# Places of their own for three iterations in the step plan of a two-attention kernel

## The chip, the cores and the metric

The kernel runs on one core of one Trainium2 chip. The metric is the device time of one execution in microseconds; lower is better. The engines are TensorE (PE), VectorE (DVE), ScalarE (ACT), GpSimd (POOL) and SyncE (SP), which here issues most DMAs.

## What is computed

Input x has 2 batches of 1024 tokens of 128 features. After a layer norm, two attentions and a mixture of experts are computed from it:

```python
xn = _layernorm(x, axis=-1)
x = x + _L0_attn_ref(xn, ...) + _L0_ffn_ref(xn, ...)
# _L0_attn_ref: 16 heads of 8; q and k are normalised to length 1
scores = g_scale * jnp.einsum('bhqd,bhkd->bhqk', q, k)      # cosine attention, no mask
# _L0_ffn_ref: attention (16 query heads, 4 key heads, rotary, causal), then top-2 of 4 experts
scores = jnp.where(causal, scores, -jnp.inf)
attn = jax.nn.softmax(scores, axis=-1)
x = x + _attention(_rmsnorm(x, g1), wq, wk, wv, wo)
x = x + _moe(_rmsnorm(x, g2), gate, w1, w2, w3)
```

## The kernel before

The kernel has a first part (norm, projections; to about 54 us), a loop over both attentions (to about 492 us), and the experts.

The loop has 8 iterations: batch (2) times group of four heads (4). An iteration has 52 **score steps** (`ALL_STEPS`, lines 53 to 60): steps 0 to 31 are cosine attention (two halves of 512 queries, 8 key tiles, two head pairs), steps 32 to 51 causal attention. In a step TensorE makes the scores of a key tile for a head pair (L1363) in two neighbouring PSUM banks, and ScalarE takes their Exp into SBUF (L773). The Exp is 1024 columns wide, but 768 in four causal steps and 512 in two. The probabilities have four buffers, one for each **value unit**. A value unit (28 an iteration, `UNITS`) multiplies one key tile's probabilities with the values (L1382) for all four heads, and adds up in bank 7; the causal units on the diagonal wait for GpSimd's mask (L649). Behind the last unit of a half VectorE transposes the sums (L1042) and divides. The Exp of a unit's first step waits until the unit four before it is done.

Beside these, **jobs** run on TensorE and are emptied by VectorE, in the same order on both:

- `max`: 18 an iteration. TensorE fills two banks with causal scores (L1300), VectorE takes the row maxima (L939, or L935 with the mask). Behind the last one VectorE makes the shift (L1024 to L1032).
- `neg_max`: the maxima are transposed (L1330), copied, and laid under the queries by four DMAs; causal step 32 waits for them.
- `rope` and `cos`: two each for every next iteration, transposes of its queries and keys (L1320, L1316), copied by VectorE (L996) and laid out by SP's DMAs. They are first needed by its first max job and by its step 0.
- `att` and `wo`: two each, in the last iteration: transposes of batch 0's causal attention (L1324) and its output projection (L1327); behind a projection VectorE adds, squares and sums, and behind the second ScalarE takes a root once the last Exp is done.

Where units and jobs stand is written in tables of numbers. `UNIT_STEPS` gives the step of each unit, `MAX_PLACES` that of each max job as (step, place): a negative step lies in the iteration before, place 0 is before the units of that step, place 1 behind them. Before the change, units stand at the same steps in all iterations. Maxima of iteration 0 have `FIRST_MAX_STEPS`, and in `max_place` iteration 1 has its first ten at `EARLY_STEPS` of iteration 0.

A planner (lines 146 to 195) walks the order and gives out the seven banks 0 to 6 by the step at which it supposes them free. Its output, not its estimate of time, goes into the program: for each step and each fill the bank, and how many Exps and how many reads by VectorE must be done before TensorE may write.

```python
READ_AFTER = {"scores": (2.0, 2.0), "max": (1.2, 2.0)}
    if kind == "scores":
        banks = min(((bank, bank + 1) for bank in range(6)), key=_later)
    else:
        banks = sorted(sorted(FREE_AT, key=lambda bank: (FREE_AT[bank], bank))[:len(after)])
    for bank, steps in zip(banks, after):
        FREE_AT[bank] = at + steps
```

TensorE's loop (lines 1420 to 1428) is: scores of step n, jobs of place 0, units, jobs of place 1. In the loop ScalarE does Exps only, in the order of steps, apart from the last chunk's halves in steps 2 to 6.

Of the kernel before, what the change touches and what calls it, by code (L numbers as in the profile page):

```python
# [86 lines left out]
for _n, _step in enumerate(UNIT_STEP):
    UNITS_AT.setdefault(_step, []).append(_n)  # L90
# [16 lines left out]


def max_place(it, n):

    if it == 0:
        return FIRST_MAX_STEPS[n], 0
    if it == 1 and n < EARLY:
        return EARLY_STEPS[n] - STEPS, 0
    step, place = MAX_PLACES[n]
    return (max(step, n - EARLY), place) if it == 1 else (step, place)
# [1435 lines left out]
```

How the kernel before makes its waits and increments, by code:

```python
            def lay_out_cos(it):  # L450
                sp.wait_ge(aux_read, fills_through("cos", it, 1))
                if it >= 2:
                    sp.wait_ge(scores_ready, (it - 2) * STEPS + COS_STEPS)
                signal = cos_laid[it % 2]
                if it == 1:
                    sp.wait_ge(rows_cleared, 6)
                for h in range(GROUP):
                    first = h % 2 * HEAD_ROWS
                    lay_out_key(signal, k_cos_t[it % 2][:, h // 2, :], first, parts_t["cos"],
                                COS_GROUP_COLS + h * HALF_COLS)
                    for i in range(2):
                        copy_rows(signal, q_cos_t[it % 2][:, h // 2, :], first + i * HALF_COLS, parts_t["cos"],
                                  h * HALF_COLS, HALF_COLS)
# [1 line left out]
            def lay_out_rope(it):  # L466
                sp.wait_ge(aux_read, fills_through("rope", it, 1))
                if it >= 2:
                    sp.wait_ge(scores_ready, (it - 1) * STEPS)
                if it < 2:
                    sp.wait_ge(rows_cleared, 2 * it + 2)
                for i in range(2):
                    lay_out_key(rope_laid[it % 2], k_causal_t[it % 2], i * HEAD_ROWS, parts_t["rope"], COS_GROUP_COLS)
                lay_out_queries(rope_laid[it % 2], q_causal_t[it % 2], parts_t["rope"])
# [8 lines left out]
            def move_cosine(b):  # L483
                sp.wait_ge(attention_normalised, 4 * GROUPS * (b + 1) - 2)
                move_attention(cos_by_token[b], att_cos[b], att_q[b][COS], slice(0, SEQ_TILES))
```

## Time and profile before

| | us |
|---|---|
| median of 3 runs | 640.7 (639.13 to 643.86) |
| profiled execution | 640.34 |
| its span, first to last instruction | 638.6 |
| mean granted TensorE clock | 0.991 |
| TensorE / ScalarE / VectorE / GpSimd busy in the span | 595.2 / 456.6 / 379.1 / 106.3 |

The profiled execution's own time and its span lie 1.7 us apart. Busy times are unions of intervals in the records; matmuls are pipelined and their ends modelled, so TensorE's busy share is high where it streams little. In a timeline "x15" means 15 instructions in a row without a notable gap, and the square brackets say how long the engine idled before a row and what ended that. One value unit shows as 8 matmul records (two for each head), one score step of 512 queries as 2.

### The profile page before, as it was taken

The page shows a single profiled execution, that of the slowest core. Times are in us where ns is not written, and L with a number is a line of the kernel's source. Part 1 is how long each engine was busy: PE and PEld are TensorE (multiplying, and loading weights), DVE is VectorE, ACT ScalarE, POOL GpSimd, SP SyncE. Part 2 cuts the span into 40 slices and gives each one's busy share as a digit, 9 for nine tenths or more (in the row PEclk, how much of TensorE's full clock was granted, in tenths as well). Part 3 has the DMA queues.
Part 4 walks back from the last instruction along what each step waited for, and adds up shares of the span by engine and source line. Part 5 has one row for each costly group of instructions (what it writes and reads, how often), then busy time and mean ns, then how long its engine had stood idle before and what let it go on. Part 6 is the DMA issues. An engine that isn't in the chain of part 4 may idle for free.

```text
span 638.6 us, 11779 instructions
## 1 busy us (share of the span) xinstructions
PE 595.2 (93%) x4094; PEld 276.3 (43%) x4094; DVE 379.1 (59%) x1094; ACT 456.6 (71%) x531; POOL 106.3 (17%) x257
## 2 busy tenths in 40 slices
PE   6879978999999999999999999999897999999996
PEld 5655323333433333343343343334332566666664
DVE  5799787556477467657646746646631384543433
ACT  1549767898998998999999899898878533422221
POOL 5387002100400210210240030021012210000000
PEclk8989999999999999999999999999999899999999
DMA  4003113212221330442326223030002100000000
GB/s 93 1 1 51 20 31 58 36 27 42 34 47 19 51 50 4 73 65 48 58 31 179 36 34 51 12 60 1 1 8 40 24 1 17 1 16 1 17 1 16
DMA packets 35304, 21.63 MB, mean 34 GB/s; under 512 B 24496, under 2 KB 31920, under 8 KB 35248
## 3 DMA queue, kind: packets, MB, share of 16 engines
...
q10 hardware_dynamic: 2400, 0.30, 0.3%
...
## 4 chain that ended last, share of the span: by engine, by line
PE 72%; ACT 13%; DVE 10%; issue 4%; DMA 1%; SPq 0%; DVEq 0%; ACTq 0%
PE ps L1382 26%; PE ps L1363 18%; ACT probs L773 12%; PE ps L1469 7%; PE ps L1454 6%; PE ps L1455 6%; PE ps L1300 5%; DVE masked_scores L935 1%; PE ps L1316 1%; DVE parts_cos L923 1%; PE ps L1320 1%; DVE parts_rope L917 1%; DVE xn L873 1%; DVE probs L1236 1%; DMA x_tok<-in_x 1%
## 5 line engine op out<-in xcount | busy, mean ns | idle before, releaser
L773 ACT ACTIVATE probs<-ps 128x1024 f32<-128x1024 f32 (+2 forms) x416 | 384.9, 993 | 51.7 <-PE ps L1363 47.2
L935 DVE CUSTOM_DVE_ANT_0 masked_scores<-ps,mask_q 128x384 bf16<-128x384 f32 (+3 forms) x256 | 111.6, 487 | 41.6 <-PE ps L1300 41.2
L1382 PE MATMUL ps<-probs,v_cos_pad 128*32 128x512 f32 x1024 | 134.7, 604 | 0.3
L1363 PE MATMUL ps<-q_cos_t,k_cos_t 64*128 64x512 f32 x512 | 113.7, 462 | 4.7 <-ACT probs L773 2.3
L649 POOL TENSOR_SCALAR_AFFINE_SELECT probs<-probs 128x512 f32<-128x512 f32 x64 | 40.3, 641 | 375.1 <-ACT probs L773 375.1
L939 DVE TENSOR_REDUCE neg_piece<-ps 128x1 f32<-128x512 f32 x128 | 82.3, 685 | 33.8 <-PE ps L1300 33.6
L1363 PEld LDWEIGHTS ps<-q_cos_t,k_cos_t 64*128 64x128 f32 x512 | 47.3, 184 | 109.8 <-ACT probs L773 96.3
L820 ACT ACTIVATE probs<-ps 128x512 f32<-128x512 f32 x48 | 28.6, 596 | 82.2 <-PE ps L1455 74.6
L1382 PE MATMUL ps<-probs,v_causal_pad 128*32 128x512 f32 (+3 forms) x768 | 76.8, 494 | 0.3
L1236 DVE TENSOR_TENSOR probs<-probs,ps 128x512 f32<-128x512 f32 x48 | 33.0, 687 | 65.0 <-ACT probs L820 60.5
L1363 PE MATMUL ps<-q_causal_t,k_causal_t 64*128 64x512 f32 (+3 forms) x384 | 64.0, 399 | 7.2 <-ACT probs L773 4.9
L1300 PE MATMUL ps<-k_causal_t,q_causal_t 33*128 33x512 f32 (+3 forms) x384 | 62.8, 362 | 8.4 <-ACT probs L773 4.5
L1363 PEld LDWEIGHTS ps<-q_causal_t,k_causal_t 64*128 64x128 f32 x384 | 31.9, 184 | 65.1 <-ACT probs L773 59.5
L1454 PE MATMUL ps<-probs,parts_cos 128*128 128x512 f32 x96 | 50.4, 607 | 0.2
L1455 PE MATMUL ps<-probs,parts_cos 128*128 128x512 f32 x96 | 49.4, 596 | 0.0
L1469 PEld LDWEIGHTS ps<-parts_rope,probs 128*128 128x128 f32 x384 | 44.6, 192 | 10.0 <-DVE probs L1236 9.5
L1469 PE MATMUL ps<-parts_rope,probs 128*128 128x128 f32 x384 | 45.8, 276 | 1.8 <-DVE probs L1236 1.7
L1300 PEld LDWEIGHTS ps<-k_causal_t,q_causal_t 33*128 33x128 f32 x384 | 35.1, 186 | 23.7 <-ACT probs L773 20.5
L1042 DVE STREAM_TRANSPOSE sums_q<-ps 128x512 f32<-128x512 f32 x32 | 22.9, 716 | 32.7 <-PE ps L1382 31.8
L1382 PEld LDWEIGHTS ps<-probs,v_cos_pad 128*32 128x32 f32 x1024 | 21.4, 108 | 36.1 <-issue 30.8
L1382 PEld LDWEIGHTS ps<-probs,v_causal_pad 128*32 128x32 f32 x768 | 18.1, 108 | 25.8 <-issue 18.0
L1455 PEld LDWEIGHTS ps<-probs,parts_cos 128*128 128x128 f32 x96 | 18.5, 193 | 23.5 <-issue 23.5
(150 smaller groups left out, 426.0 us busy)
## 6 DMA issues: line engine op xcount, KB each, us to landing
...
```

Source lines behind the costliest of these rows:

```text
L649: pool.affine_select(out=triangle, in_=triangle, compare_op=ALU.is_ge, fill=0.0, base=0, pattern=[[0, GROUP], [1, P]], channel_multiplier= ...
L773: act.activation(step_probs(n), step_scores(n), ACT.Exp).then_inc(probs_ready, 1)
L820: act.activation(gated[k % 2], ps[:, k % 2, :], ACT.Silu).then_inc(experts_done["silus"], 1)
L935: ins = dve.tensor_tensor_reduce(out=masked_scores[:, head % 2, at:at + keys], in0=scores, in1=mask_q[:, BANK - keys:BANK], scale=-1.0, sc ...
L939: ins = dve.tensor_reduce(to, scores, AX.X, ALU.max, negate=True)
L1236: dve.tensor_tensor(hidden[e % 2][:, h, :], gated[k % 2], ps[:, 2 + k % 2, :], ALU.mult)\
L1300: ins = pe.matmul(aux(m + i)[:, at - keys:at], rounded(q_causal_t[it % 2][rows, pair, t * P:(t + 1) * P]), rounded(k_causal_t[it % 2][rows ...
L1363: ins = pe.matmul(slot(n)[:, i, at:at + width], rounded(keys[:, j * P:(j + 1) * P]), rounded(queries[:, q0:q0 + width]), start=True, stop= ...
L1382: ins = pe.matmul(acc[32 * h:32 * h + 32, lo:], v, unit_probs(n)[:, h, lo:], start=j == 0, stop=True, skip_group_check=True)
L1454: pe.matmul(ps[:, k % 2, :], w_1[:, e, h * P:(h + 1) * P], tokens, start=True, stop=True)
L1455: pe.matmul(ps[:, 2 + k % 2, :], w_3[:, e, h * P:(h + 1) * P], tokens, start=True, stop=True)\
L1469: ins = pe.matmul(ps[:, 4 + e % 2, t * DIM:(t + 1) * DIM], hidden[e % 2][:, h, t * P:(t + 1) * P], w_2[:, e * HT + h, :], start=h == 0, st ...
```

## The change

Units get steps of their own in iterations 0, 1 and 7 (`OWN_UNIT_STEPS`), max jobs and the maxima's transpose too (`OWN_MAX_PLACES`, `OWN_NEG_MAX_PLACES`). The rope and cos jobs that iteration 0 does for iteration 1 move, and so do the attention and projection jobs of iteration 7. `max_place` and its tables are gone. The order of instructions on each engine follows, and so do the planner's banks and waits. What is computed stays.

```diff
-UNIT_STEP = [it * STEPS + step for it in range(ITERS) for step in UNIT_STEPS]
+OWN_UNIT_STEPS = {
+    0: (6, 7, 12, 12, 14, 17, 19, 20, 22, 23, 24, 26, 29, 29, 31, 34, 36, 38, 41, 41, 43, 45, 47, 50, 51, 53, 55, 55),
+    1: (5, 9, 11, 13, 15, 16, 18, 19, 22, 22, 24, 26, 28, 30, 32, 34, 36, 39, 42, 42, 44, 44, 47, 49, 51, 53, 54, 55),
+    ITERS - 1: (5, 7, 9, 11, 15, 16, 18, 20, 22, 24, 25, 27, 29, 31, 31, 33, 36, 40, 40, 40, 44, 45, 47, 49, 53, 53, 54, 57),
+}
+UNIT_STEP = [it * STEPS + step for it in range(ITERS) for step in OWN_UNIT_STEPS.get(it, UNIT_STEPS)]
...
-NEG_MAX_PLACE = (25, 0)
+OWN_MAX_PLACES = {
+    0: ((6, 0), (7, 0), (7, 0), (8, 1), (9, 0), (11, 0), (12, 0), (12, 0), (12, 1), (15, 0), (16, 1), (18, 1), (19, 1), (19, 1), (22, 0), (23, 0), (23, 1), (24, 1)),
+    1: ((-22, 1), (-21, 1), (-19, 1), (-17, 1), (-15, 1), (-12, 0), (-10, 0), (-8, 0), (-3, 1), (-2, 1), (0, 0), (2, 1), (4, 1), (6, 0), (7, 0), (10, 0), (16, 0), (16, 1)),
+    ITERS - 1: ((-25, 1), (-23, 1), (-20, 0), (-19, 1), (-16, 0), (-13, 0), (-12, 0), (-11, 0), (-9, 0), (-7, 1), (0, 1), (2, 1), (5, 0), (6, 1), (8, 1), (10, 0), (12, 0), (15, 1)),
+}
+NEG_MAX_PLACE, OWN_NEG_MAX_PLACES = (25, 0), {0: (27, 1), 1: (25, 0), ITERS - 1: (22, 0)}
...
-FIRST_MAX_STEPS = (6, 7, 8, 10, 11, 13, 14, 16, 17, 18, 19, 20, 21, 22, 23, 25, 26, 27)
-FIRST_NEG_MAX_PLACE, FIRST_ROPE_PLACES, FIRST_COS_PLACES = (29, 0), ((12, 0), (15, 0)), ((30, 0), (31, 1))
-EARLY, EARLY_STEPS = 10, (30, 32, 34, 36, 38, 40, 42, 44, 47, 49)
+FIRST_ROPE_PLACES, FIRST_COS_PLACES = ((4, 0), (16, 1)), ((4, 1), (29, 0))
+ATTENTION_PLACES, OUTPUT_PLACES = ((34, 0), (38, 1)), ((42, 1), (52, 0))
...
-        out += [(base + 3, 0, ("att", it, 0)), (base + 4, 0, ("att", it, 1)), (base + 28, 0, ("wo", it, 0)), (base + 32, 0, ("wo", it, 1))]
+        for kind, places in (("att", ATTENTION_PLACES), ("wo", OUTPUT_PLACES)):
+            out += [(base + step, place, (kind, it, n)) for n, (step, place) in enumerate(places)]
```

The new file is one line shorter above the engines' code, so L1363 (scores) is L1362 there, L1382 (units) L1381, L1300 (max fills) L1299, L1327 (projection) L1326.

Three places of TensorE's order. First iteration 0, from the max job of step 11 on: L1300 fills for maxima, L1382 is a unit, L1363 a step's scores, L1320 a rope transpose. Before:

```order
L1300 MATMUL ps<-k_causal_t0,q_causal_t0 128x512 x2
L1382 MATMUL ps<-probs,v_cos_pad 32x512 x4
L1363 MATMUL ps<-q_cos_t0,k_cos_t0 128x512 x2
L1320 MATMUL ps<-ident,parts_rope 80x128 x4
L1363 MATMUL ps<-q_cos_t0,k_cos_t0 128x512 x2
L1300 MATMUL ps<-k_causal_t0,q_causal_t0 128x512 x2
L1382 MATMUL ps<-probs,v_cos_pad 32x512 x4
```

Now, from the same step on:

```order
L1299 MATMUL ps<-k_causal_t0,q_causal_t0 128x512 x2
L1362 MATMUL ps<-q_cos_t0,k_cos_t0 128x512 x2
L1299 MATMUL ps<-k_causal_t0,q_causal_t0 128x512 x4
L1381 MATMUL ps<-probs,v_cos_pad 32x512 x8
L1299 MATMUL ps<-k_causal_t0,q_causal_t0 128x128 x2
L1299 MATMUL ps<-k_causal_t0,q_causal_t0 128x384 x2
L1362 MATMUL ps<-q_cos_t0,k_cos_t0 128x512 x4
L1381 MATMUL ps<-probs,v_cos_pad 32x512 x4
```

Between the scores of steps 12 and 13 there are now three max jobs (the sixth, seventh and eighth, counted from 0) and two units, where one rope transpose stood.

Second, iteration 6 from the causal unit of 384 columns (step 39) on; L1300 or L1299 are here the maxima of iteration 7. Before:

```order
L1382 MATMUL ps<-probs,v_causal_pad0 32x384 x4
L1363 MATMUL ps<-q_causal_t0,k_causal_t0 128x512 x6
L1382 MATMUL ps<-probs,v_causal_pad0 32x256 x4
L1382 MATMUL ps<-probs,v_causal_pad0 32x128 x4
L1363 MATMUL ps<-q_causal_t0,k_causal_t0 128x512 x4
L1382 MATMUL ps<-probs,v_causal_pad0 32x512 x8
```

Now:

```order
L1299 MATMUL ps<-k_causal_t1,q_causal_t1 128x512 x2
L1381 MATMUL ps<-probs,v_causal_pad0 32x384 x4
L1362 MATMUL ps<-q_causal_t0,k_causal_t0 128x512 x2
L1299 MATMUL ps<-k_causal_t1,q_causal_t1 128x512 x2
L1362 MATMUL ps<-q_causal_t0,k_causal_t0 128x512 x2
L1299 MATMUL ps<-k_causal_t1,q_causal_t1 128x512 x2
L1362 MATMUL ps<-q_causal_t0,k_causal_t0 128x512 x2
L1381 MATMUL ps<-probs,v_causal_pad0 32x256 x4
L1381 MATMUL ps<-probs,v_causal_pad0 32x128 x4
L1362 MATMUL ps<-q_causal_t0,k_causal_t0 128x512 x2
L1299 MATMUL ps<-k_causal_t1,q_causal_t1 128x128 x2
L1299 MATMUL ps<-k_causal_t1,q_causal_t1 128x384 x2
```

Max jobs have come between scores that followed each other; the units kept their steps.

Third, iteration 7 around step 32; L1327 or L1326 is the output projection, L1323 an attention transpose. Before:

```order
L1382 MATMUL ps<-probs,v_cos_pad 32x512 x4
L1363 MATMUL ps<-q_cos_t1,k_cos_t1 128x512 x2
L1363 MATMUL ps<-q_causal_t1,k_causal_t1 128x512 x2
L1327 MATMUL ps<-w_o,parts_rope 128x128 x4
L1382 MATMUL ps<-probs,v_cos_pad 32x512 x4
L1363 MATMUL ps<-q_causal_t1,k_causal_t1 128x512 x2
L1363 MATMUL ps<-q_causal_t1,k_causal_t1 128x384 x2
```

Now:

```order
L1362 MATMUL ps<-q_cos_t1,k_cos_t1 128x512 x4
L1381 MATMUL ps<-probs,v_cos_pad 32x512 x8
L1362 MATMUL ps<-q_causal_t1,k_causal_t1 128x512 x4
L1381 MATMUL ps<-probs,v_cos_pad 32x512 x4
L1362 MATMUL ps<-q_causal_t1,k_causal_t1 128x384 x2
L1323 MATMUL ps<-ident,att_causal 128x128 x4
L1362 MATMUL ps<-q_causal_t1,k_causal_t1 128x384 x2
```

The projection behind step 32 is gone from there, and a transpose stands behind step 34.

The banks cannot be seen in these rows. By lines 146 to 195 they are, for the scores of a few steps (the number behind a step is how many steps back the Exp lies that it waits for; 2 with two bank pairs in turn, 3 with three):

```
iteration 6, steps 39 to 50   before: 3 3 3 3 3 3 3 3 3 3 3 3
                              after:  5 2 2 2 2 2 8 2 2 5 3 3
iteration 7, steps 14 to 51   before: 2 at each step, banks (1,2) and (4,5)
                              after:  6 3 2 4 at steps 14 to 17, 3 from there on, banks (0,1), (2,3), (4,5)
iteration 0, steps 31 to 46   before: 2 at each step; after: 2, but 7 at step 35
iterations 2 to 5             the same distances before and after
```

## Rows read from the trace of the kernel before

**Rows 1.** The page, part 1: busy time of each engine.

```profile
PE 595.2 (93%) x4094; PEld 276.3 (43%) x4094; DVE 379.1 (59%) x1094; ACT 456.6 (71%) x531; POOL 106.3 (17%) x257
```

**Rows 2.** Busy time in stages, cut where Exps of steps start; columns as headed.

```profile
core 0: us, PE busy (x) PEld busy (x) DVE busy (x) ACT busy (x) POOL busy (x), PEclk, DMA share, GB/s
54.19:100.28 46.09, 39.03 (x276) 17.04 (x274) 36.61 (x98) 32.66 (x35) 5.76 (x4) 1.00 0.19 30
100.28:123.09 22.81, 21.02 (x172) 8.41 (x170) 15.97 (x39) 17.59 (x21) 6.54 (x23) 1.00 0.31 49
123.09:130.35 7.26, 6.73 (x60) 2.49 (x58) 1.26 (x3) 7.26 (x9) 0.71 (x2) 1.00 0.50 79
130.35:148.12 17.77, 16.85 (x127) 6.10 (x127) 12.97 (x55) 15.55 (x18) 0.00 (x0) 1.00 0.07 12
148.12:175.13 27.01, 26.83 (x216) 10.48 (x208) 14.27 (x25) 24.94 (x29) 6.67 (x24) 1.00 0.27 43
...
175.13:227.27 52.14, 51.10 (x405) 19.51 (x401) 32.73 (x100) 48.02 (x53) 7.16 (x25) 1.00 0.23 37
383.60:397.51 13.91, 13.63 (x114) 5.03 (x110) 9.73 (x41) 13.38 (x14) 0.47 (x1) 1.00 0.34 55
...
408.70:417.06 8.36, 8.36 (x66) 2.94 (x58) 5.32 (x10) 7.67 (x9) 0.00 (x0) 1.00 0.24 39
417.06:435.51 18.45, 17.47 (x146) 6.58 (x138) 6.89 (x13) 17.16 (x22) 6.96 (x24) 1.00 0.27 44
435.51:450.57 15.06, 14.64 (x122) 5.82 (x118) 10.93 (x43) 13.53 (x14) 0.19 (x1) 1.00 0.01 2
450.57:471.23 20.66, 18.56 (x133) 6.89 (x132) 10.95 (x38) 17.34 (x20) 0.00 (x0) 1.00 0.01 2
471.23:492.30 21.07, 18.33 (x150) 6.70 (x149) 4.76 (x10) 17.55 (x21) 4.24 (x7) 1.00 0.19 31
```

**Rows 3.** ScalarE's timeline: start, us, what, count, idle before; iterations 6 and 7.

```profile
422.07 12.83 ACT L773 ACTIVATE probs<-ps 128x512 f32<-128x512 f32 x15 [0.35 <-PE ps L1363]
...
473.59 3.41 ACT L773 ACTIVATE probs<-ps 128x1024 f32<-128x1024 f32 x4 [1.32 <-PE ps L1363]
477.34 4.40 ACT L773 ACTIVATE probs<-ps 128x512 f32<-128x512 f32 x5 [0.34 <-PE ps L1363]
...
485.91 2.85 ACT L773 ACTIVATE probs<-ps 128x1024 f32<-128x1024 f32 x3 [1.04 <-PE ps L1363]
```

**Rows 4.** TensorE's timeline, iterations 6 and 7: scores, max fill, units, projection.

```profile
402.31 0.50 PE L1363 MATMUL ps<-q_cos_t,k_cos_t 64*128 64x512 f32 x2
402.65 0.40 PE L1300 MATMUL ps<-k_causal_t,q_causal_t 33*128 33x512 f32 x2
402.90 0.49 PE L1363 MATMUL ps<-q_cos_t,k_cos_t 64*128 64x512 f32 x2
403.32 1.06 PE L1382 MATMUL ps<-probs,v_cos_pad 128*32 128x512 f32 x8
...
405.39 1.92 PE L1382 MATMUL ps<-probs,v_cos_pad 128*32 128x512 f32 x16
407.24 0.96 PE L1363 MATMUL ps<-q_cos_t,k_cos_t 64*128 64x512 f32 x6
...
470.97 1.16 PE L1327 MATMUL ps<-w_o,parts_rope 128*128 128x128 f32 x8
```

**Rows 5.** VectorE in iteration 0: its busy time in one window, first max job.

```profile
61.20:94.30 33.10, 26.69 (x86) 1.00 0.16 25
...
61.73 1.29 DVE L939 TENSOR_REDUCE neg_piece<-ps 128x1 f32<-128x512 f32 x2 [0.98 <-PE ps L1300]
```

**Rows 6.** TensorE's timeline, iteration 0: transpose of the maxima, scores of step 32.

```profile
95.01 0.30 PE L1330 MATMUL ps<-ident,neg_max_parts 128*128 128x128 f32 x1 [0.62 <-DVE neg_max_parts L1032]
...
99.68 0.50 PE L1363 MATMUL ps<-q_causal_t,k_causal_t 64*128 64x512 f32 x2 [0.91 <-DMA q_causal_t<-neg_max_t]
```

**Rows 7.** Timeline behind the last Exp: ScalarE's root, VectorE's last transpose of sums.

```profile
493.72 0.19 ACT L779 ACTIVATE s_mean<-s_mean 128x8 f32<-128x8 f32 x1
...
493.80 0.72 DVE L1042 STREAM_TRANSPOSE sums_q<-ps 128x512 f32<-128x512 f32 x1 [10.17 <-PE ps L1382]
```

More of the change, by code:

```diff
@@ L101 @@
 MAX_PLACES = ((-26, 0), (-25, 1), (-22, 0), (-21, 0), (-19, 1), (-16, 0), (-2, 1), (0, 0), (1, 1), (6, 1), (8, 0), (10, 0), (12, 0), (14, 0), (15, 1), (17, 0), (19, 0), (21, 1))
-NEG_MAX_PLACE = (25, 0)
-ROPE_PLACES, COS_PLACES = ((-13, 1), (-3, 0)), ((-5, 0), (25, 1))
-FIRST_MAX_STEPS = (6, 7, 8, 10, 11, 13, 14, 16, 17, 18, 19, 20, 21, 22, 23, 25, 26, 27)
-FIRST_NEG_MAX_PLACE, FIRST_ROPE_PLACES, FIRST_COS_PLACES = (29, 0), ((12, 0), (15, 0)), ((30, 0), (31, 1))
-EARLY, EARLY_STEPS = 10, (30, 32, 34, 36, 38, 40, 42, 44, 47, 49)
[L109 to L116, printed above, removed]
+OWN_MAX_PLACES = {
[4 more added lines that the diff above has]
+NEG_MAX_PLACE, OWN_NEG_MAX_PLACES = (25, 0), {0: (27, 1), 1: (25, 0), ITERS - 1: (22, 0)}
+ROPE_PLACES, COS_PLACES = ((-13, 1), (-3, 0)), ((-5, 0), (25, 1))
+FIRST_ROPE_PLACES, FIRST_COS_PLACES = ((4, 0), (16, 1)), ((4, 1), (29, 0))
+ATTENTION_PLACES, OUTPUT_PLACES = ((34, 0), (38, 1)), ((42, 1), (52, 0))
 def jobs_of(it):
@@ L123, in jobs_of @@
     out = []
-    out += [(base + step, place, ("max", it, n)) for n in range(len(MAX_JOBS)) for step, place in (max_place(it, n),)]
-    step, place = NEG_MAX_PLACE if it else FIRST_NEG_MAX_PLACE
+    out += [(base + step, place, ("max", it, n)) for n, (step, place) in enumerate(OWN_MAX_PLACES.get(it, MAX_PLACES))]
+    step, place = OWN_NEG_MAX_PLACES.get(it, NEG_MAX_PLACE)
     out += [(base + step, place, ("neg_max", it, 0))]
```

## The prediction

> **What bounds the kernel now.** I read the page's busy times first, then the stage windows cut at the Exp of a step, then the ScalarE and TensorE timelines of the last two iterations, then iteration 0. TensorE is busy 93% of the span, ScalarE 71% [rows 1]. The loop runs from the first Exp at 54.19 us to the last one's end at 492.30 us. The middle iterations are alike: 52.14 us each (the stage from 175.13 to 227.27 [rows 2]). Three are not: iteration 0 takes 46.09 + 22.81 = 68.9 us, iteration 1 7.26 + 17.77 + 27.01 = 52.04, iteration 7 15.06 + 20.66 + 21.07 = 56.79 [rows 2]. Iteration 7 is 4.65 us longer than a middle one although it has no maxima, rope or cos work for a next iteration. So the question is what paces a step.
>
> ScalarE's pace is a step of Exp: 15 of them, steps 37 to 51 of iteration 6, run in 12.83 us, back to back but for small cuts [rows 3]. A 1024-column Exp comes every 0.91 us in such a run (52 steps of all widths: about 45.7 us). TensorE's pace is the sum of its pieces, read as start to start [rows 4]: scores 0.34, then a max fill 0.25, scores 0.42 before a value unit, a unit 1.0 (its 1.06 laps over the next), two units in a row 1.85, an output projection 1.16. For a middle iteration that gives about 49 to 50 us. Both are under 52.14. What is left is coupling: score step n may only be issued when the Exp that last used its two PSUM banks is done. With two bank pairs that is Exp n-2: scores n-1 are issued as Exp n-3 ends, scores n have to be there two Exps (1.82 us) later, and of that 0.34 goes to scores n-1 and about 0.5 to scores n and the hand-over. So 0.98 us of other work fits between two score steps: one unit just does, unit plus fill or two units do not. With three pairs it is Exp n-3 and one such bunch is swallowed.
>
> The trace shows both. Steps 37 to 51 of iteration 6 have three pairs and take 12.83 us. The same 15 steps of iteration 7 have two pairs, the same value units at the same steps and one max job fewer, and take from 477.34 to 492.30 = 14.96 us; two units at step 44 alone cost 1.04 us of ScalarE [rows 3]. In step 32 an output projection and a unit cost 1.32 us [rows 3, 4].
>
> By TensorE's busy share a reader would call it full. The Trainium skill (Perfetto Trace Analysis, Identifying the Most-Contended Engine) says that matmul busy share is no good measure of how near the roofline one is; by the share alone the sum below would be near nothing (the third rival), by the rows of iterations 6 and 7 it is not.
>
> **The change, part by part.** No instruction is added or removed; 18 max jobs an iteration, 28 units and all others stay. Each term is a stretch's time before, less a price from the patterns.
>
> Iteration 7. By the planner's rules the new places give three bank pairs from step 14 to the end (before: two pairs from step 11 on). Steps 0 to 13: jobs and units alternate as in iteration 6, which takes 13.91 us where iteration 7 takes 15.06, because the attention transposes stood at steps 3 and 4 [rows 2]. Steps 14 to 31: now 20.66 us. After: 18 scores at 0.34 to 0.42 (6.6), 11 units (10.85, two of them paired), one fill and the shift's transpose (0.5) give 18.0 at the most, and 18 Exps at 0.91 give 16.4; since most units no longer wait for a switch behind scores I take 17.1, near the mean. Steps 32 to 51: now 21.07 us. ScalarE's floor is 12.83 for steps 37 to 51 plus 4.2 for 32 to 36 (three at 0.91, two of 768 columns at 0.71) = 17.0; TensorE has 20 scores of all widths (about 6), ten units' worth of value work (about 8), two transposes and one projection (2.3) = 16.3. I take 17.2. Sum: 56.79 to 48.2, **-8.6 us**.
>
> Iteration 6. It takes three more max jobs of iteration 7 (10 ahead in place of 7). Five stand in steps 39 to 45, and the plan falls from three pairs to two from step 39 to 48. Steps 24 to 31, 8.36 us, lose one unit-and-fill bunch: 7.7. Steps 32 to 51 with the gap behind them, 18.45 us: two units at step 44 cost 1.0 again in place of 0.15, the pair of short ones at 42 0.3, fills beside units at 32, 36 and 39 0.2 more than now, and VectorE must read five jobs (1.3 to 1.5 us each) in about 6 us, 0.4. That is 20.3. Sum **+1.2 us**. Bound: the same kind of stretch in iteration 0, two pairs and ten jobs, takes 22.81 [rows 2], so +4.4 at worst.
>
> Iteration 0, steps 0 to 31. VectorE sets this: from 61.2 to 94.3 us it is busy 26.69 of 33.10 us [rows 5], and TensorE waits for it, at last 0.62 us for the shift before the maxima's transpose at 95.01 [rows 6]. The 6.4 us of idle VectorE are holes between fills set one a step. Now they come in bunches (1,2 at step 7; 6,7,8 at 12; 12,13 at 19; 15,16 at 23), so VectorE has the next when one ends. Rope and cos of iteration 1, at step 4, cost VectorE two copies (1.4 us) in its idle time before the maxima, where it sat 0.98 us [rows 5]; the first max job starts 0.8 us later. One rope copy less and the same sums and jobs: 26.0 us from 62.5 is 88.5 at the earliest. I followed the queue by its waits: hole 0.4 behind the first job (unit 0 stands between), 1.8 behind job 8 (job 9 waits for Exp 13, and step 12's Exp had waited for unit 2, now behind jobs 6 and 7), 0.6 elsewhere. So maxima end at 91.3, and the transpose stands at 92.1 in place of 95.01. From there the old chain takes 4.67 us to step 32 through four DMAs (95.01 to 99.68, 0.91 of it waited [rows 6]). The new order puts four steps, three units, a transpose and two fills between (5.5 us), so the DMA hides and step 32 comes at 97.6: **-2.2 us**, less than the 2.9 of the transpose. If no hole closes this is 0; if all do, -4.
>
> Iteration 0, steps 32 to 51, 22.81 us. Two pairs before and after. Pairs of units at 42 and 44, each with a fill, cost ScalarE over 1 us each; only the short pair at 41 is left, fills and units take turns, and units 14 and one fill are done already. I count 20 steps by pattern (0.91 with a fill, 1.0 with a unit, 1.3 with unit and transpose): 20.3. **-2.5 us**, and 0 to -3.5.
>
> Iteration 1. Steps 0 to 7: five jobs come here, so 7.26 becomes about the middle's 8.0. Steps 8 to 23: only three jobs are left of eight, three pairs at 13 to 16 and 20 to 25, so 17.77 goes to 15.7 (ScalarE's floor 14.6). The rest, 27.01, as now. **-1.4 us**.
>
> Iterations 2 to 5 keep both order and bank distances: 0.
>
> Tail. The second output projection runs behind the last scores, and VectorE adds, squares and sums behind it (about 2 us) before ScalarE's root; now the root stands at 1.4 us behind the last Exp and is hidden by the table load, and VectorE's last transpose of the sums starts at 1.5 [rows 7]. Adding it up, both chains meet about 1.6 to 1.7 behind: **+0.2 us**, at most +1.5 if the projection delays the last four units by its whole 1.16.
>
> Sum: -8.6 + 1.2 - 2.2 - 2.5 - 1.4 + 0.2 = -13.3 us, against the profiled execution's own 640.34: 627.0 us. The median of the runs is 640.7, 0.4 above; I leave the prediction at 627.0.
>
> **Rivals.** (1) Only iteration 7 pays. For it: the price of bunches is firm only where both cases are in one trace, iterations 6 and 7. Iteration 0 then gains 1, iteration 1 0.5 and iteration 6 costs 3: 640.3 - 7.5 - 1.5 + 3 = 634 or less, down to 631. (2) The third pair buys less than the pattern says, since units now also wait for Exps and slots of the probabilities (four): iteration 7 gains 4, the rest 1: 635 to 636, within 1%. (3) TensorE is full, a shift of places shifts the idle time. For it: 26.83 of 27.01 us busy in iteration 1's second part [rows 2]. Against it: iteration 7, 18.33 of 21.07. It gives 638 to 642. (4) Slower: VectorE's reads gate the scores. From step 13 of iteration 0 on, score steps stand on banks that a bunch of fills has just used, so they wait for reads (step 13 for the first half of job 8). If fill and read do not overlap in a bunch, a job costs 0.4 + 0.15 + 1.4 = 1.95 us, 18 of them 35, the transpose comes at 100.5 and iteration 0 loses 5.5; the five jobs at steps 39 to 45 of iteration 6 lose 5, and the third pair in iteration 7 is held up for its first half, leaving -4: 647. It decides from the point where such a job costs over 1.9 us. Against it: the trace's first halves are read while the second is filled.
>
> **How the numbers follow.** About 1% (6.4 us) is what a measurement of this kernel can tell from no change. The sum as it stands (623 to 631) 0.63; rival 1 (631 to 634) 0.22; rivals 2 and 3 0.11; rival 4 0.04. Faster by over 1% takes the first two and a little of their edges: 0.86; within 1% 0.10; slower 0.04. The range takes the first two cases: 623 to 634.
>
> **What would show it.** Iteration 7 from first to last Exp in 47 to 50 us, its last 20 steps in 17 to 18; iteration 6's last 20 about 2 us longer than now; the maxima's transpose of iteration 0 at 91 to 93.5 with no DMA wait before step 32; iterations 2 to 5 at 52.1. It would be wrong if ScalarE still stops over 0.3 us behind single units in iteration 7, or if TensorE's waits for VectorE's reads grow in iterations 0 or 6.

## The result, and the profile after

The changed kernel takes 635.5 us (median of 20 runs, 632.63 to 641.77), the kernel before on the same chip 640.8. The ratio is 0.9921, 95% interval 0.9898 to 0.9944: faster by 0.8%, which is within 1%, where 627.0 us and a range of 623 to 634 were forecast. Even the fastest of the 20 is 5.6 us over 627.0 (the fastest of the kernel before took 639.09). Medians, here and below, hold all runs, and ratios leave out runs over 1.5% above the fastest of the same kernel, so the two differ a little where a kernel has many long runs. The profiled execution took 640.86 us, span 638.1. It is one of the longer runs: the mean granted clock is 0.977 in it, and 0.975 to 0.990 in the 20, and the time goes with it, from 632.6 us at 0.988 to 641.8 at 0.975. So this trace shows what the long runs lose, and stages at a clock of 1.00 show what the order brings.

The stage windows of the changed kernel, columns as in [rows 2]: iteration 0 in two parts, iteration 1 in three, iteration 6 from step 24 in two, iteration 7 in three.

```profile
53.97:106.67 52.70, 46.99 (x286) 19.33 (x284) 36.55 (x99) 32.66 (x35) 4.59 (x3) 0.84 0.18 29
106.67:127.16 20.49, 20.14 (x166) 8.65 (x166) 15.86 (x39) 17.67 (x20) 7.21 (x24) 1.00 0.31 49
127.16:135.02 7.86, 6.96 (x66) 3.01 (x62) 6.92 (x30) 7.65 (x8) 0.00 (x0) 1.00 0.50 79
135.02:151.34 16.32, 16.07 (x120) 5.07 (x120) 7.16 (x30) 15.23 (x17) 0.00 (x0) 1.00 0.06 10
151.34:178.40 27.06, 26.89 (x215) 10.83 (x211) 14.39 (x25) 24.96 (x29) 6.67 (x24) 1.00 0.27 43
412.39:420.51 8.12, 8.12 (x64) 2.73 (x56) 3.86 (x7) 7.65 (x10) 0.00 (x0) 1.00 0.24 38
420.51:440.51 20.00, 18.51 (x160) 7.43 (x152) 12.46 (x34) 17.54 (x22) 6.44 (x23) 1.00 0.25 41
440.51:454.19 13.68, 13.02 (x112) 5.38 (x110) 10.88 (x47) 13.35 (x15) 0.72 (x2) 1.00 0.01 2
454.19:471.71 17.52, 17.44 (x129) 4.93 (x127) 3.33 (x11) 16.82 (x19) 0.00 (x0) 1.00 0.01 3
471.71:489.00 17.29, 17.20 (x146) 7.85 (x148) 6.42 (x12) 17.03 (x20) 4.24 (x7) 1.00 0.22 35
```

Against [rows 2] iteration 7 fell from 56.79 to 48.49 us. The first row is the loss: steps 0 to 31 of iteration 0 took 52.70 us in place of 46.09, at a granted clock of 0.84. In ScalarE's timeline iteration 7 now runs almost without a cut, where [rows 3] had gaps of 1.04 and 1.32 us:

```profile
471.71 12.34 ACT L772 ACTIVATE probs<-ps 128x1024 f32<-128x1024 f32 x14 [0.23 <-PE ps L1362]
484.25 4.75 ACT L772 ACTIVATE probs<-ps 128x1024 f32<-128x1024 f32 x6 [0.20 <-PE ps L1362]
```

In iteration 0 TensorE's windows (us, busy, records, granted clock, DMA) and its timeline at steps 5 and 6:

```profile
60.00:64.00 4.00, 2.05 (x13) 0.89 0.01 2
64.00:68.00 4.00, 4.00 (x18) 0.50 0.00 0
68.00:72.00 4.00, 3.24 (x18) 0.76 0.00 0
72.00:76.00 4.00, 3.60 (x18) 0.67 0.00 0
76.00:80.00 4.00, 3.44 (x20) 0.50 0.00 0
80.00:84.00 4.00, 3.48 (x18) 0.55 0.00 0
84.00:88.00 4.00, 3.54 (x32) 1.00 0.10 16
...
61.48 0.50 PE L1362 MATMUL ps<-q_cos_t,k_cos_t 64*128 64x512 f32 x2 [1.24 <-ACT probs L772]
62.63 0.50 PE L1362 MATMUL ps<-q_cos_t,k_cos_t 64*128 64x512 f32 x2 [0.65 <-DVE parts_t_rope L995]
```

TensorE idles 1.24 and 0.65 us behind the new jobs of step 4. The second wait is for VectorE's copy of these jobs; the first is for an Exp that came late, and e1 below shows it without them. TensorE is busy 2.05 of 4 us there, and in the next four it runs at 0.50, which is 1.2 GHz; in the profile of the kernel before this stage was at 1.00 throughout. The Trainium skill (TensorE: Matmul & The Clock Gate, HAM oscillation — how this bites in real kernels) tells of two kernels that lose time so: one whose bursts start throttled behind long waits, and one in which short idles between groups of matmuls are enough. This window agrees with the second.

### The profile page after: what moved, and what is told of

It is laid out like the page before. It is cut to its first block, busy times and chain, and to the rows that moved or that the text cites. A ratio compares the mean times of both kernels' runs of the same rounds, so it can differ in the third digit from the quotient of the medians.

```text
span 638.1 us, 11806 instructions
## 1 busy us (share of the span) xinstructions
PE 600.0 (94%) x4094; PEld 279.7 (44%) x4094; DVE 381.5 (60%) x1094; ACT 456.2 (71%) x531; POOL 105.7 (17%) x257
## 4 chain that ended last, share of the span: by engine, by line
PE 75%; ACT 10%; DVE 10%; issue 3%; DMA 1%; SPq 0%; DVEq 0%; ACTq 0%
PE ps L1381 28%; PE ps L1362 19%; ACT probs L772 9%; PE ps L1468 7%; PE ps L1453 6%; PE ps L1454 6%; PE ps L1299 5%; PE ps L1315 1%; DVE parts_cos L922 1%; DVE xn L872 1%; PE ps L1319 1%; DVE probs L1235 1%; DMA x_tok<-in_x 1%; DVE probs L902 1%; DVE probs L905 1%
## 5 line engine op out<-in xcount | busy, mean ns | idle before, releaser
L1381 PE MATMUL ps<-probs,v_cos_pad 128*32 128x512 f32 x1024 | 138.8, 621 | 0.4
L1362 PE MATMUL ps<-q_cos_t,k_cos_t 64*128 64x512 f32 x512 | 113.3, 465 | 6.7 <-ACT probs L772 2.4
L1362 PEld LDWEIGHTS ps<-q_cos_t,k_cos_t 64*128 64x128 f32 x512 | 47.4, 186 | 109.5 <-ACT probs L772 92.4
L1381 PE MATMUL ps<-probs,v_causal_pad 128*32 128x512 f32 (+3 forms) x768 | 76.9, 495 | 0.5
L1299 PE MATMUL ps<-k_causal_t,q_causal_t 33*128 33x512 f32 (+3 forms) x384 | 64.5, 374 | 5.5 <-ACT probs L772 3.5
L1362 PE MATMUL ps<-q_causal_t,k_causal_t 64*128 64x512 f32 (+3 forms) x384 | 63.3, 394 | 1.7 <-ACT probs L772 0.8
L1362 PEld LDWEIGHTS ps<-q_causal_t,k_causal_t 64*128 64x128 f32 x384 | 32.0, 184 | 57.0 <-ACT probs L772 52.4
L1299 PEld LDWEIGHTS ps<-k_causal_t,q_causal_t 33*128 33x128 f32 x384 | 36.3, 191 | 26.9 <-ACT probs L772 20.2
L1381 PEld LDWEIGHTS ps<-probs,v_cos_pad 128*32 128x32 f32 x1024 | 21.9, 109 | 39.6 <-issue 34.2
L1381 PEld LDWEIGHTS ps<-probs,v_causal_pad 128*32 128x32 f32 x768 | 17.9, 108 | 25.3 <-issue 17.9
```

Of the source, the lines that this page charges most:

```text
L1299: ins = pe.matmul(aux(m + i)[:, at - keys:at], rounded(q_causal_t[it % 2][rows, pair, t * P:(t + 1) * P]), rounded(k_causal_t[it % 2][rows ...
L1362: ins = pe.matmul(slot(n)[:, i, at:at + width], rounded(keys[:, j * P:(j + 1) * P]), rounded(queries[:, q0:q0 + width]), start=True, stop= ...
L1381: ins = pe.matmul(acc[32 * h:32 * h + 32, lo:], v, unit_probs(n)[:, h, lo:], start=j == 0, stop=True, skip_group_check=True)
```

## The experiments

Times are medians in us; the ratio is to the kernel before in runs on the same chip. "Under 0.98" counts runs of a mean granted clock under 0.980. Of the changed kernel these were 7 of 20, of the kernel before 2 of 103 in the runs beside these experiments. "Stage" is steps 0 to 31 of iteration 0 plus the rest of it, in the profiled run (46.09 + 22.80 before, 52.70 + 20.49 changed), "tail" from the last Exp to the end (146.3 and 149.1).

| | median | ratio, 95% | under 0.98 | stage | clock in steps 0 to 31 | tail |
|---|---|---|---|---|---|---|
| e1 | 640.1 | 0.9991, 0.9958 to 1.0024 | 0 of 12 | 49.90 + 24.32 | 0.97 | 149.7 |
| e2 | 639.2 | 0.9972, 0.9941 to 1.0003 | 1 of 12 | 46.30 + 21.62 | 0.96 | 145.1 |
| e3 | 635.2 | 0.9928, 0.9900 to 0.9955 | 1 of 12 | 46.76 + 20.50 | 1.00 | 150.4 |
| e4 | 633.8 | 0.9892, 0.9836 to 0.9948 | 1 of 6 | 46.81 + 20.51 | 0.96 | 146.4 |
| e5 | 633.9 | 0.9892, 0.9850 to 0.9933 | 1 of 6 | 46.86 + 22.26 | 1.00 | 145.0 |
| e6 | 644.7 | 1.0019, 0.9979 to 1.0059 | 5 of 12 | 52.85 + 20.84 | 0.94 | 150.0 |
| e7 | 642.4 | 1.0021, 0.9992 to 1.0051 | 6 of 12 | 53.92 + 20.72 | 0.87 | 150.3 |
| e8 | 636.2 | 0.9941, 0.9915 to 0.9967 | 0 of 12 | 47.99 + 20.49 | 1.00 | 150.0 |
| e9 | 638.3 | 0.9923, 0.9888 to 0.9957 | 0 of 12 | 46.11 + 22.80 | 1.00 | 149.5 |
| e10 | 633.1 | 0.9865, 0.9817 to 0.9913 | 1 of 6 | 52.57 + 20.51 | 0.84 | 147.2 |
| e11 | 632.1 | 0.9841, 0.9798 to 0.9885 | 0 of 6 | 48.69 + 20.50 | 0.96 | 145.9 |
| e12 | 654.3 | 1.0140, 1.0090 to 1.0191 | 3 of 6 | 56.18 + 23.91 | 0.82 | 146.4 |
| e13 | 638.7 | 0.9953, 0.9931 to 0.9976 | 1 of 12 | 48.16 + 22.92 | 1.00 | 149.9 |
| e14 | 653.9 | 1.0194, 1.0159 to 1.0229 | 1 of 6 | 51.32 + 23.92 | 0.97 | 146.3 |

**The parts apart: e1, e2, e9.** e1 is the changed kernel with all of iteration 0's places old, and iteration 1's early jobs new:

```diff
-    0: (6, 7, 12, 12, 14, 17, ...),
-    0: ((6, 0), (7, 0), (7, 0), (8, 1), ...),
+    0: ((6, 0), (7, 0), (8, 0), (10, 0), ...),
```

> The changed kernel with iteration 0 put back (its units, maxima, rope, cos and the maxima's transpose at the places of before); iterations 1 and 7 keep their new places. Theory A (the loss sits in iteration 0, because TensorE runs at 1.2 GHz there in part of steps 6 to 15): the first 32 steps take 46 us again, the runs lie within 2 us of each other, mean granted clock 0.988 or more, and the time is 640.8 - 8.3 (iteration 7) + 1.3 (6) - 0.5 (1) + 2.8 (behind the last Exp) = 636. Theory B (the planner's banks and waits of iterations 1 and 7 cost what is missing): still 52 us somewhere outside iteration 0, and the time stays near 640 in some runs.

A miss: not the old 46.09 + 22.80 but 49.90 + 24.32, with the clock at 0.97 and 0.93, and a median of 640.1 in place of 636. In steps 0 to 31 TensorE's order is that of the kernel before, with no job at step 4. What differs is who came first at the start of the loop, VectorE's multiplication into parts_cos or GpSimd's copy of the queries (CAST). The kernel before:

```profile
55.23 1.22 DVE L923 TENSOR_TENSOR parts_cos<-probs,parts_cos 128x1024 fp32r<-128x1024 f32 x1
55.24 2.97 POOL L636 CAST q_cos_t<-rest_of_q 128x2048 fp32r<-128x2048 f32 x1
56.48 1.03 ACT L773 ACTIVATE probs<-ps 128x1024 f32<-128x1024 f32 x1 [0.37 <-DVE parts_cos L923]
```

and e1, with the wait at step 5 and two windows of TensorE:

```profile
53.50 1.90 POOL L634 CAST q_cos_t<-rest_of_q 128x2048 fp32r<-128x2048 f32 x1
53.52 2.96 DVE L921 TENSOR_TENSOR parts_cos<-probs,parts_cos 128x1024 fp32r<-128x1024 f32 x1
56.52 1.02 ACT L771 ACTIVATE probs<-ps 128x1024 f32<-128x1024 f32 x1 [2.12 <-DVE parts_cos L921]
60.08 0.49 PE L1361 MATMUL ps<-q_cos_t,k_cos_t 64*128 64x512 f32 x2 [1.98 <-ACT probs L771]
...
57.50:61.50 4.00, 1.60 (x12) 1.00 0.12 22
61.50:65.50 4.00, 4.00 (x20) 0.57 0.00 0
```

Where VectorE starts first it takes 1.22 us; where GpSimd does, VectorE takes 2.91 to 2.96, the Exp of step 2 starts 1.6 to 1.8 us later, and TensorE waits for Exps at step 5. VectorE is first in the profiles of the kernel before, e2, e4, e5, e7, e8, e9 and e13, GpSimd in those of the changed kernel, e1, e3, e6, e10, e11, e12 and e14. In six of these latter eight TensorE's clock goes to half between 61 and 64 us; e3 and e14, whose waits at steps 5 and 6 are filled, do not have that fall, and in the eight with VectorE first there is none between the first Exp and 69 us. So this fall goes with the race of these two engines and not with the edit: e1 has it without the early jobs, and e2, e4 and e7 have the early jobs without it. Its price with one and the same order: e5, with steps 0 to 31 as in e1 and VectorE first, takes 46.86 us for them, e1 49.90.

e2 has iteration 0's places alone:

```diff
-    1: (5, 9, 11, ...),
-    ITERS - 1: (5, 7, 9, ...),
-ATTENTION_PLACES, OUTPUT_PLACES = ((34, 0), (38, 1)), ((42, 1), (52, 0))
+ATTENTION_PLACES, OUTPUT_PLACES = ((3, 0), (4, 0)), ((28, 0), (32, 0))
```

> The kernel before with iteration 0's new places alone (iterations 1 and 7 at their old ones). Theory A: iteration 0 takes 73 us in place of 69 in runs in which the clock falls, and 65 to 67 in others, so runs spread over 6 us or more, about 637 to 645, mean clock from 0.975 to 0.99. Theory B': bunches of max jobs stall the scores by themselves, at any clock: all runs near 645, spread as before.

Iterations 0 and 1 together come 1.3 us shorter than before in its profile (67.92 + 51.74 against 68.89 + 52.05), and steps 0 to 31 not at all; 65 to 67 was expected for iteration 0 where the clock holds. e9 has iteration 7 alone (the entries 0 and 1 of the three tables, rope and cos old):

> The kernel before with the changed order of iteration 7 alone: its units, its max jobs (ten ahead, in iteration 6), the maxima's transpose, and attention and projection jobs as changed, the second projection at step 52. Iterations 0 and 1 keep their old order. If the parts add: iteration 0 stays 46.1 + 22.8, iteration 1 52.0, iteration 6 53.2, iteration 7 48.5, from the last Exp to the end 149 to 150; span 634.5, median 635.5 to 636.5, and the granted clocks of its runs as before the change (0.984 to 0.995), with a run over 640 in four at most. If the clock of iteration 0 depends on what comes later, it spreads to 642 like the changed kernel.

As expected by parts: iteration 7 48.47, iteration 6 53.26, iteration 0 as before, tail 149.5. Its median missed the 635.5 to 636.5 expected, on a chip on which the kernel before has 643.8, and four of its 12 runs took over 640 us, where at most one in four was expected. Its ratio, 0.9923, is that of the whole change, 0.9921. So, within these intervals (about 2 us either way), iteration 7 less its costs is all that the change brings on the median. That what iterations 0 and 1 gain at full clock goes in iteration 0's clock is a reading of this, not shown by itself.

**The tail: e4, e10.** Only the second projection's place differs.

```diff
-ATTENTION_PLACES, OUTPUT_PLACES = ((34, 0), (38, 1)), ((42, 1), (52, 0))
+ATTENTION_PLACES, OUTPUT_PLACES = ((34, 0), (38, 1)), ((42, 1), (46, 1))   # e4; (49, 1) in e10
```

> The changed kernel with the second output projection at step 46 in place of 52 (behind the last scores). Behind the last Exp the changed kernel took 149.1 us, the kernel before 146.3. If the projection and VectorE's work behind it (root at 2.7 us behind the last Exp, not 1.4) make the 2.8 us, it goes back to 146.5 and the median to about 633. If GpSimd's adds beside VectorE's normalisation make it, which start 3.3 us earlier by the clock of the last Exp, under 1 us comes back.

> The changed kernel with its second output projection at step 49, place 1, in place of step 52. Theory A (the end of the changed kernel is late because VectorE can only start the last adds and squares behind that projection): from the last Exp to the end 145.5 to 147 in place of 149 to 150, iteration 7 stays within 0.6 us of 48.5; in runs with a clock of 0.99 or more the time is 629.5 to 631.5. Theory B (what follows the last Exp is late for its granted clock alone): 149 to 150 stays. The runs spread up to 642 as in the changed kernel, since iteration 0 is untouched.

The tail went from 149.1 to 146.4 and 147.2; the place costs iteration 7 1.25 and 1.08 us (49.74 and 49.58), where at most 0.6 was expected of e10. Of the changed kernel, VectorE's and ScalarE's timelines behind the last Exp, which ends at 489.00:

```profile
488.66 0.69 DVE L1003 TENSOR_TENSOR xn<-xn,ps 128x512 f32<-128x512 f32 x1 [5.84 <-PE ps L1326]
491.10 0.54 DVE L965 TENSOR_SCALAR s_mean<-s_mean 128x8 f32<-128x8 f32 x1
491.56 0.70 DVE L1041 STREAM_TRANSPOSE sums_q<-ps 128x512 f32<-128x512 f32 x1
...
494.71 1.75 DVE L977 TENSOR_TENSOR parts_cos<-xn,s_var 128x512 f32<-128x512 f32 x1
...
491.68 0.21 ACT L778 ACTIVATE s_mean<-s_mean 128x8 f32<-128x8 f32 x1 [1.16 <-DVE s_mean L965]
```

The root stands 2.7 us behind the last Exp, in place of 1.4 [rows 7], and waits for VectorE. In e10 it doesn't, and starts 1.4 us behind the end of the last Exp at 490.08:

```profile
491.50 0.19 ACT L778 ACTIVATE s_mean<-s_mean 128x8 f32<-128x8 f32 x1
```

The late root moves what follows against GpSimd: the second multiplication of L977 takes 1.75 us and lies in the middle of GpSimd's additions to x_tok (before, it took 0.68 and began together with the first of them, at 496.36):

```profile
493.04 2.87 POOL L661 TENSOR_TENSOR x_tok<-x_tok,xn 128x512 f32<-128x512 f32 x2
```

The Trainium skill (SBUF — State Buffer, Who interferes with whom) says that a VectorE instruction with two SBUF inputs contends with a GpSimd one that reads SBUF; the 1.75 us agree. No run took GpSimd's work away, so how much of the 1.07 us is its doing stays open.

**Which part of iteration 0: e6, e7, e13, e12.** Each puts one table's entry for iteration 0 back (e6 the max jobs, e7 the first 16 units, e13 rope and cos); e12 makes the rope and cos edit alone in the kernel before.

```diff
-FIRST_NEG_MAX_PLACE, FIRST_ROPE_PLACES, FIRST_COS_PLACES = (29, 0), ((12, 0), (15, 0)), ((30, 0), (31, 1))
+FIRST_NEG_MAX_PLACE, FIRST_ROPE_PLACES, FIRST_COS_PLACES = (29, 0), ((4, 0), (16, 1)), ((4, 1), (29, 0))
```

> The changed kernel with only the max jobs and the maxima's transpose of iteration 0 back at their old steps, one a step; units, rope and cos jobs as changed. Theory A1 (bunched max jobs make TensorE wait and the clock fall): steps 0 to 31 of iteration 0 take 46 to 47 us at a granted clock of 0.98 or more, the runs' clocks lie at 0.986 to 0.992, median 632.5 to 634. Theory A2 (the late units, none between steps 7 and 12, do it): 50 us or more in some of the runs, clocks 0.975 to 0.989 as in the changed kernel, median 635 to 637.

> The changed kernel with only the first 16 value units of iteration 0 back at their old steps (9 and 11 in place of two at 12); max jobs bunched as changed, rope and cos as changed. Theory A2 (late units): clocks of the runs 0.986 to 0.992, steps 0 to 31 in 46 to 47 us, median 632.5 to 634. Theory A1 (bunched max jobs): clocks 0.975 to 0.989 as in the changed kernel, median 635 to 638.

> The changed kernel with the rope and cos jobs of iteration 0 back at their old places (12, 15, 30, 31), units and max jobs bunched as changed. Theory A3: TensorE's waits at steps 5 and 6 are gone, first max job at 7.5 us behind the first Exp, steps 0 to 31 in 46 to 47.5 us, the runs' clocks 0.986 or more, median 632.5 to 634.5. Theory A1/A2: clocks down to 0.975 in a third of the runs and a median of 635 or more.

> The kernel before with the rope and cos jobs of iteration 0 alone at their new places (the first of each at step 4, the second at 16 and 29); every unit and max job as before. Theory A3 (the copies of step 4 stand ahead of the first max job and make TensorE wait 1.2 and 0.6 us at steps 5 and 6, and the clock falls behind that wait): steps 0 to 31 take 48 us or more in some runs, the runs' clocks reach down to 0.980 or less, median 641 to 645. Theory A1/A2 (the bunches or the late units do it): steps 0 to 31 in 46 to 47.5 us, clocks as in the kernel before (0.984 to 0.995), median 640 to 641.5.

Theories A1 and A2 fell: e6 and e7 are slower than the changed kernel, over every forecast made for them, and have as many runs of low clock. In e13 steps 0 to 31 are at 1.00, but take 48.16 us, and the rest 22.92 in place of 20.49; its median, 638.7, missed A3's 632.5 to 634.5. The new order of units and maxima was made for the early rope jobs, which may be why. e12 was to decide for A3. TensorE's timeline and windows of it:

```profile
60.96 0.49 PE L1363 MATMUL ps<-q_cos_t,k_cos_t 64*128 64x512 f32 x2 [1.17 <-ACT probs L773]
62.10 0.50 PE L1363 MATMUL ps<-q_cos_t,k_cos_t 64*128 64x512 f32 x2 [0.65 <-DVE parts_t_rope L996]
...
58.00:62.00 4.00, 2.28 (x16) 1.00 0.11 18
62.00:66.00 4.00, 3.84 (x16) 0.56 0.00 0
66.00:70.00 4.00, 4.00 (x22) 0.58 0.00 0
...
82.00:86.00 4.00, 3.56 (x20) 0.62 0.45 66
86.00:90.00 4.00, 3.77 (x18) 0.50 0.68 111
90.00:94.00 4.00, 3.42 (x18) 0.50 0.02 6
```

The same two waits, and the clock at half behind them; the stage lost 10.1 us, and the median, 654.3, is far over A3's 641 to 645. But this is a profile with GpSimd first, and e1 has a longer wait at step 5 and the same fall without the jobs, so neither can be put down to them. What the jobs do shows in the counts: under 0.98 are 24 of 74 runs of the kernels that have them and fill nothing (the changed kernel, e2, e4, e6, e7, e10, e12), and 2 of 42 of those that do not have them (e1, e5, e9, e13). They make a low clock more frequent; through which wait, no run separates. e12 also showed a price far away: iterations 2 to 5 take 52.92 to 53.31 us each in place of 52.13, at full clock. The planner carries its banks' free times along, and by its output 35 of 52 score steps in each of iterations 2 to 6 now wait for the Exp two steps back, where it was 32. Places of four jobs in iteration 0 cost 4.4 us in iterations 2 to 6 (264.7 against 260.4). In e2, which has the same four places, the number is 32 and these iterations take 260.8; this fits the banks as the cause, which no run shows by itself.

**Filling the waits: e3, e14, e8, e11.** e3 (in the changed kernel) and e14 (in e12) put idle products ahead of the scores of steps 5 and 6; e8 and e11 make scores twice.

```diff
-                if 2 <= n <= 4:
+                if 2 <= n <= 6:                                # e3, e14
                     warm_up(WARM_UP, SUMS_BANK)
...
+                    for again in range(2 if 5 <= n <= 24 else 1):   # e8; e11: 5 to 14, and e10's places
```

> The changed kernel with the short products on the identity that stand ahead of the scores of steps 2 to 4 now also ahead of steps 5 and 6, where TensorE idles 1.24 and 0.65 us in the changed kernel. It adds 24 records of work (some 3 us of TensorE at 2.4 GHz). Theory A: no fall of the clock at 63 us, steps 0 to 31 in 46 us or less, median 631 to 633. If instead the order by itself makes the stall (B'), it is the changed kernel's time plus 1 to 2 us: 636 to 637.

> The kernel before with the early rope and cos jobs of iteration 0, and TensorE's six 128-column products into bank 7, which stand ahead of the scores of steps 2 to 4, also ahead of those of steps 5 and 6: they fill half of the two waits. Theory A3 (the clock falls because TensorE waits there): the clock stays at 1.00 from 62 to 70 us, steps 0 to 31 take 47 to 50 us, the median falls from 654.3 to 645 to 648, and what is left over the kernel before (6 us) is order and banks: iterations 1 to 6 at about 53 each. If the falls have another cause, steps 0 to 31 stay at 52 us or more in the profile and the median above 650.

> The changed kernel, in which TensorE makes the scores of steps 5 to 24 of iteration 0 twice, the second over the first in the same banks: 20 times 0.34 to 0.4 us more of TensorE work at full clock, which fills the places where it waits for Exps and for VectorE's reads. Theory A (a fall of the granted clock behind such waits is what iteration 0 lost): steps 0 to 31 take 46 to 48 us at a clock of 0.97 or more in place of 52.7 at 0.84, the slowest runs above 638 vanish, median 633 to 635. Theory B (TensorE's order, not its clock, is the bound there): the 7 to 8 us of added work come on top, median 640 or more.

> The same, and TensorE makes the scores of steps 5 to 14 of iteration 0 twice, the second over the first (3.5 us more of its work). Theory A (iteration 0's clock falls where TensorE waits in those steps): steps 0 to 31 take 46.8 to 47.6 us at a clock of 1.00, no run at a clock under 0.983, median 630.5 to 632.5. Theory B (falls come with a chance that such work does not change): runs up to 641 as without it, median not under that kernel's by more than 1 us.

In the profiles the filled fall is gone. e3, steps 0 to 31:

```profile
54.00:100.76 46.76, 42.95 (x310) 1.00 0.19 31
```

and e14, where the next fall came later, behind a stretch with TensorE busy 5.26 of 8 us:

```profile
62.00:70.00 8.00, 8.00 (x64) 1.00 0.00 1
82.00:90.00 8.00, 5.26 (x40) 1.00 0.55 85
90.00:94.00 4.00, 4.00 (x24) 0.57 0.08 15
```

But e14's median did not come down, against what was expected (653.9, where e12 has 654.3): its runs still reach 0.975. Two waits filled leave the others. Its steps 0 to 31 take 51.32 us at a clock of 0.97, over the 47 to 50 expected and 5.2 us over the kernel before, so about half of e12's 10.1 us was not the clock. Nor did e3's: 635.2 is the changed kernel's 635.5 within the noise and missed the 631 to 633 expected, though only one of its 12 runs is under 0.98. The fall behind steps 5 and 6 explains the profiled run, and little of the median. With the scores of steps 5 to 24 doubled (e8) no run of 12 was under 0.983, where 7 of 20 had been under 0.98; but the maxima's copy came 1.3 us later than in e3 (42.28 against 41.03 us behind the first Exp), and the median, 636.2, is no better than the changed kernel's, and over the 633 to 635 expected. That e8's longest runs would stay under 638 was wrong too (640.3). e11, with ten steps doubled and the projection at step 49, is the fastest tried: 632.1 us against 643.8 on the same chip, 628.9 at a clock of 0.997; its profile missed in steps 0 to 31 (48.69 us at 0.96, where 46.8 to 47.6 at 1.00 were expected). Its ratio of 0.9841 lies clear of the change's 0.9921; e10, the same without doubling, has 0.9865, so that the doubling itself adds something is not shown.

**A mixed version: e5**, with iteration 0's first 16 units, maxima, rope and cos old, the projections at 39 and 42:

> The changed kernel with two things taken back. In iteration 0 the first 16 value units, the max jobs, the maxima's transpose and the rope and cos jobs stand where they stood before the change (the last 12 units of iteration 0 and all of iterations 1, 6 and 7 stay new); and the second output projection goes from step 52 to step 42, place 1, the first to step 39. Theory A (what the change lost is the granted clock of iteration 0, which falls where TensorE waits for bunched jobs, and a projection behind the last scores): steps 0 to 31 of iteration 0 take 46.1 us, the rest of it 20.5, iteration 1 51.3, iteration 7 48.5 to 49.5, and from the last Exp to the end 146.4; span 630, median 631 to 632, and a narrower spread than the changed kernel's 632.6 to 641.8. Theory B (the spread is of the new order of units and banks as a whole): the runs spread as before and the median is 634 or more.

Steps 0 to 31 took 46.86 us and the tail 145.0, but the rest of iteration 0 22.26 (clock 0.92) and iteration 1 52.72. Five of six runs lie at 632.7 to 634.8, 0.7 to 2.8 us above the 631 to 632 forecast for it, and the sixth took 642.6 at a clock of 0.978, so the spread is not narrower either.

## Why the prediction was wrong, step by step

| step of the sum | forecast | profiled run | e3, at 1.00 in the whole loop |
|---|---|---|---|
| iteration 7 | -8.6 | -8.3 | -8.3 |
| iteration 6 | +1.2 | +1.3 | +1.3 |
| iteration 0, steps 0 to 31 | -2.2 | +6.6 | +0.7 |
| iteration 0, the rest | -2.5 | -2.3 | -2.3 |
| iteration 1 | -1.4 | -0.8 | -0.8 |
| iterations 2 to 5 | 0 | +0.4 | +0.4 |
| tail | +0.2 | +2.8 | +4.0 |
| sum | -13.3 | -0.3 | -5.0 |

Behind the loop e3's clock falls too: it is 0.78 in the 12 us behind the last Exp, and its tail is the longest of all.

**What held.** The price of bank pairs and bunches. Iteration 7's parts were forecast at 13.9, 17.1 and 17.2 and took 13.68, 17.52 and 17.29; iteration 6's last 28 steps at 7.7 and 20.3, measured 8.12 and 20.00; iteration 0's last 20 steps at 20.3, measured 20.49. All of these lie in stretches of clock 1.00, and e9 gives the same for iteration 7 by itself.

**What failed: "Iteration 0, steps 0 to 31", -2.2 us** (its own times, 99.68 and 97.6, give 2.1). In two ways. First, the maxima's transpose was to come at 37.9 us behind the first Exp, and comes at 40.7 even at full clock (e3), as before (40.8). VectorE's work was forecast rightly (26.0, measured 26.09 in e2 and e3), its holes were not: they summed to 4.7 us in e3 and 6.4 in e2, where about 2.8 were forecast. Bunching did cut the stretch from the first max job's start to the copy of the transpose, from 33.62 us to 30.75 in e3 and 32.44 in e2. But in e3 the first job began 2.7 us later, not 0.8, since VectorE had lost the race and then also waited for ScalarE (1.30 below); in e2, where it had not, the first job did begin 0.8 later. Either way the gain is gone: 46.76 us in e3 and 46.30 in e2 for the stage, against 46.09 before. Second, the sum was made at full clock throughout, and no rival spoke of a fall, although [rows 2] have the clock as a column and iteration 0 already had TensorE idle 7 of 46 us. In the profiled run the falls cost about 5.9 us (52.70 against e3's 46.76). Rope and cos at step 4 were costed on VectorE alone ("in its idle time"); on TensorE the scores of step 6 wait for their copy (0.65 us, in e2 0.60, in e4 0.89), and low clocks become more frequent. The wait of 1.24 at step 5 comes of the race, which the sum could not see in a profile that had VectorE first. VectorE's timeline of e3:

```profile
59.93 1.23 DVE L922 TENSOR_TENSOR parts_cos<-probs,parts_cos 128x1024 fp32r<-128x1024 f32 x1 [1.30 <-ACT parts_cos L718]
64.28 1.29 DVE L938 TENSOR_REDUCE neg_piece<-ps 128x1 f32<-128x512 f32 x2 [1.19 <-PE ps L1299]
65.95 8.90 DVE L938 TENSOR_REDUCE neg_piece<-ps 128x1 f32<-128x512 f32 x14 [0.38 <-PE ps L1299]
75.07 0.29 DVE L934 CUSTOM_DVE_ANT_0 masked_scores<-ps,mask_q 128x128 bf16<-128x128 f32 x1 [0.23 <-PE ps L1299]
78.59 0.29 DVE L934 CUSTOM_DVE_ANT_0 masked_scores<-ps,mask_q 128x128 bf16<-128x128 f32 x1 [2.05 <-PE ps L1299]
```

The bunch of the first jobs works as forecast (8.90 us without a hole). The hole ahead of job 9 was forecast at 1.8 and is 2.05; e2, whose clock fell at that place, has a second one of 1.86 ahead of the short jobs. In the profiled run the transpose comes at 46.6.

**"Tail", +0.2 us.** The bound named was +1.5 for the units behind the projection. The path was another: projection, add, square, sum, root. It was put at "about 2 us" behind the projection and hidden by the table load; VectorE's add starts 0.3 us before the last Exp ends, and the rest takes 2.7. The forecast of both chains meeting 1.6 to 1.7 us behind the last Exp missed by 1.0 to 1.1. The profiles divide the 2.8 us. At the same clock of 0.72 in the 12 us behind the last Exp, e10, with the projection earlier, has a tail 2.0 us shorter than the changed kernel (147.2, 149.1). With the projection at e10's place and the clock at 0.86, e11 has another 1.3 less (145.9), and it lies 0.4 under the kernel before (146.3, at 0.86). So about 2.0 is the projection's place and about 1.3 TensorE's clock. The clock goes with the place too: all eight profiles with the projection at step 52 have 0.72 to 0.78 there and tails of 149.1 to 150.4, the other eight 0.72 to 1.00 and 145.0 to 147.2. The forecast had no term for it.

**"Iteration 1", -1.4 us.** Steps 8 to 23 took 16.32 us and not 15.7 (and the forecast's own parts, 8.0, 15.7 and 27.01, add up to -1.3). **"Iterations 2 to 5: 0":** iteration 3 is 0.35 us longer in each kernel that has the early rope and cos jobs and in none without (e1, e5, e9, e13); why is open.

**The rivals.** The first (only iteration 7 pays, 634 or less) was nearest in its reason, and e9 bears it out as far as its interval goes: that part alone gives the same ratio. What it lacked was a cost, 2.8 us of tail. The fourth (VectorE's reads gate the scores; iteration 0 loses 5.5) has nearly the profiled run's number and not its cause: at full clock the loss is 0.7.

The median follows from these within about 1 us: 640.8, less 9.0 for the loop at full clock (438.1 to 429.1 us from first to last Exp, e3), plus 2.8 for the tail, is 634.6. That is about what the order does when the clock holds in the loop; of the 13.3 us forecast, 4.5 are missing in the loop and 2.6 in the tail. The last 0.9 may be the more frequent falls; no run separates them.
